# A third DRAM accumulator for the routed tiles, and the shared expert's weights split by ScalarE and VectorE

**Profiler page.** The page is one execution under the profiler, slowest core; times in us unless marked ns, Lnnn a source line. Parts: engine busy times, 40 slices in busy tenths (PEclk is TensorE's granted clock), DMA queues, the critical chain, the costliest instruction groups (busy, mean ns, idle before and its releaser), DMA issues. The chain is left out here.

```text
span 1383.6 us, 30939 instructions
## 1 busy us (share of the span) xinstructions
PE 1223.4 (88%) x7526; PEld 1041.7 (75%) x7526; DVE 1054.6 (76%) x2435; ACT 862.3 (62%) x3067; POOL 644.6 (47%) x438
## 2 busy tenths in 40 slices
PE   4369999999999999999999999997489957899991
PEld 2258888888888888888888888886367856788881
DVE  5857888888888888888888787784976548866662
ACT  1338888888888888888887888884123324433330
POOL 4524444444444444444444444441507747866662
PEclk7689999999999999999999999998599978999996
DMA  7042101011110101111000000000105455666667
GB/s 225 31 155 63 35 27 33 27 33 31 29 36 27 33 27 33 28 31 36 27 14 3 0 0 0 0 0 30 48 1 174 155 164 160 120 108 112 110 109 208
DMA packets 75075, 85.71 MB, mean 62 GB/s; under 512 B 14097, under 2 KB 69522, under 8 KB 74642
## 3 DMA queue, kind: packets, MB, share of 16 engines
q1 hardware_dynamic: 57346, 62.32, 15.2%
q0 software_dynamic: 14448, 19.31, 8.0%
q10 hardware_dynamic: 3232, 3.46, 0.7%
HBM read 61.57 MB, written 38.43 MB: 72 GB/s over the span
## 5 line engine op out<-in xcount | busy, mean ns | idle before, releaser
L1029 POOL TENSOR_TENSOR prob<-prob,inv 128x1024 f32<-128x1024 f32 x64 | 153.9, 2405 | 267.6 <-DVE inv L897 267.6
L787 ACT ACTIVATE prob<-psum,nmx,rstd_q 128x256 f32<-128x256 f32 (+1 forms) x512 | 255.3, 537 | 0.0
L653 PE MATMUL psum<-w_split,h_now 128*128 (+1 forms) x384 | 157.8, 411 | 8.7 <-DVE h_now L951 8.1
L1033 POOL TENSOR_TENSOR rstd<-ms_eps,half_const 128x4 f32<-128x4 f32 x64 | 88.6, 1384 | 162.1 <-DVE ms_eps L865 162.1
L1509 POOL DMA_INDIRECT acc<-y_out,xs_t x79 | 122.7, 1553 | 84.1 <-DMA acc<-y_out,xs_t 44.4
L767 ACT ACTIVATE squares<-qk_tok 128x128 f32<-128x128 f32 x512 | 152.2, 305 | 7.4 <-DVE qk_tok L858 7.2
L655 PE MATMUL psum<-w_split,h_now 128*128 (+1 forms) x384 | 152.1, 396 | 0.0
L654 PE MATMUL psum<-w_split,h_now 128*128 (+1 forms) x384 | 152.0, 396 | 0.0
L700 PEld LDWEIGHTS psum<-probT,v_ring 128*128 128x128 f32 x1024 | 120.7, 193 | 13.2 <-ACT probT L801 13.0
L700 PE MATMUL psum<-probT,v_ring 128*128 128x128 f32 x1024 | 128.5, 279 | 0.0
L653 PE MATMUL psum<-keys,qT 128*128 128x386 f32 x256 | 121.7, 476 | 0.0
(11 more groups left out here) (277 smaller groups left out, 3700.5 us busy)
## 6 DMA issues: line engine op xcount, KB each, us to landing
xs<-in_pads SPq DMA_DIRECT2D x45, 273.0 KB, 3.4
xs_t<-xs SPq DMA_DIRECT2D x79, 136.5 KB, 2.5
x_acc<-in_w_ex SPq DMA_DIRECT2D x9, 608.0 KB, 3.9
w_stage<-in_w_groups SPq DMA_DIRECT2D x48, 96.0 KB, 1.9
stage<-in_w_ex SPq DMA_DIRECT2D x7, 608.0 KB, 4.4
sh_raw<-in_w_sh SPq DMA_DIRECT2D x1, 2304.0 KB, 9.0
acc<-in_pads SPq DMA_DIRECT2D x1, 2176.0 KB, 10.1
x_acc<-in_x SPq DMA_DIRECT2D x2, 1024.0 KB, 14.4
```

Of the source, the lines that this page charges most:

```text
L653: t.matmul(out, lhs[1], rhs[0], start=start, stop=False)
L787: ins = a.activation(prob[:, h, lo:hi], psum[:, SC_BANK + h, lo:hi], ACT.Exp, bias=nmx[:, c, h:h + 1], scale=rstd_q[:, h:h + 1], accum_out ...
L1029: g.tensor_tensor(prob[:, :, at], prob[:, :, at], bc(inv[:, 0, :], 2, 2 * P), ALU.mult).then_inc(s["prob_ready"], 1)
L1033: g.tensor_tensor(rstd[:, 0, :], ms_eps[:, 0, :], half_const[:, 0:HG], ALU.pow).then_inc(s["rstd_ready"], 1)
```

**Timings so far.**

| | us |
|---|---|
| time, median of 3 (1384.79 to 1388.04) | 1385.86 |
| the profiled execution's own time | 1385.39 |
| its span | 1383.6 |
| PE busy | 1223.4 (88%) |
| DVE busy | 1054.6 (76%) |
| ACT busy | 862.3 (62%) |
| POOL busy | 644.6 (47%) |

**Reference program.**

```python
h = layernorm(x) * (1 + cb) + sb
probs = softmax(h @ router_w.T)                      # 16 experts
top_vals, top_idx = top_k(probs, 4)                  # normalised to sum 1 -> comb
y = einsum('eni,eih->enh', silu(h @ w_gate[e]) * (h @ w_up[e]), w_down[e])   # width 176
routed = einsum('enh,ne->nh', y, comb)
shared = silu(h @ sh_gate) * (h @ sh_up) @ sh_down   # width 704
out = x + gb * (routed + sigmoid(h @ sh_gate_w) * shared)
```

**Modification.** There are three accumulators in place of two: tile i adds into accumulator i % 3, accumulators 1 and 2 are set to zero during the attention, and at the end three are loaded and VectorE adds in two passes. The high part of the shared weights is now one ScalarE copy; the low part is made by VectorE in six slices (128 columns of each of the four gate and up blocks and 256 columns of down), two before the router's softmax and one after each of the first four shared-expert steps. TensorE waits for slice g before step g.

```diff
+NACC = 3
-        acc = [nc.dram_tensor(f"acc{b}", (S + P, HID), F32).ap() for b in range(2)]
+        acc = [nc.dram_tensor(f"acc{b}", (S + P, HID), F32).ap() for b in range(NACC)]
...
-                    sp.dma_start(acc[1].rearrange("(t p) n -> p t n", p=P), bc(pads[:, 0:HID], 1, NT + 1)).then_inc(filled, 16)
+                    for b in range(1, NACC):
+                        sp.dma_start(acc[b].rearrange("(t p) n -> p t n", p=P), bc(pads[:, 0:HID], 1, NT + 1)).then_inc(filled, 16)
...
+            def wait_added(eng, t):
+
+                eng.wait_ge(f[f"added{t % NACC}"], 16 * (t // NACC + 1))
...
                         if t >= NXS:
-                            sp.wait_ge(f[f"added{t % 2}"], 16 * ((t - NXS) // 2 + 1))
+                            wait_added(sp, t - NXS)
...
                     for n in range(NTG):
                         sp.dma_start(fin_a[:, n * TPG:(n + 1) * TPG, :], acc[0][n * TG:(n + 1) * TG, :].rearrange("(t p) n -> p t n", p=P)).then_inc(fin_in[n], 16)
+                        sp.dma_start(fin_c[:, n * TPG:(n + 1) * TPG, :], acc[2][n * TG:(n + 1) * TG, :].rearrange("(t p) n -> p t n", p=P)).then_inc(fin_in[n], 16)
...
-                        if g == 0:
-                            pe.wait_ge(f["sh_split"], 1)
+                        if g < NSH:
+                            pe.wait_ge(f["sh_split"], g + 1)
...
+                    act.wait_ge(f["sh_in"], 16)
+                    a.copy(w_sh[:, 0, :], sh_raw[:]).then_inc(f["sh_high"], 1)
...
-                    pool.wait_ge(f["sh_in"], 16)
-                    g.tensor_scalar(w_sh[:, 0, :], sh_raw[:], 1.0, 0.0, ALU.mult, ALU.add).then_inc(f["sh_high"], 1)
                     for half in range(2):
                         pool.wait_ge(f["var2"], half + 1)
                         rstd_half(half).then_inc(f["rstd2"], 1)
-                        if half == 0:
-                            pool.wait_ge(f["sh_high"], 1)
-                        c = slice(half * SH_COLS // 2, (half + 1) * SH_COLS // 2)
-                        ins = g.tensor_tensor(w_sh[:, 1, c], sh_raw[:, c], w_sh[:, 0, c].bitcast(F32), ALU.subtract)
-                    ins.then_inc(f["sh_split"], 1)
...
-                        if i >= 2:
-                            pool.wait_ge(f[f"added{i % 2}"], 16 * (i // 2))
-                        g.indirect_dma_start(acc[i % 2][:], bass.IndirectOffsetOnAxis(ap=xs_t[:, i % NXS, ROW - 1:ROW].bitcast(U32), axis=0),
-                                             y_out[:, i % NY, :], None, compute_op=ALU.add).then_inc(f[f"added{i % 2}"], 16)
+                        if i >= NACC:
+                            wait_added(pool, i - NACC)
+                        g.indirect_dma_start(acc[i % NACC][:], bass.IndirectOffsetOnAxis(ap=xs_t[:, i % NXS, ROW - 1:ROW].bitcast(U32), axis=0),
+                                             y_out[:, i % NY, :], None, compute_op=ALU.add).then_inc(f[f"added{i % NACC}"], 16)
...
+                    def sh_low(j):
+
+                        dve.wait_ge(f["sh_high"], 1)
+                        for lo, parts, width in ((j * P, 2 * KH, P), (2 * KH * SHW + j * HID, 1, HID)):
+                            def cols(t):
+                                if parts == 1:
+                                    return t[:, lo:lo + width]
+                                return t[:, 0:parts * SHW].rearrange("p (c n) -> p c n", c=parts)[:, :, lo:lo + width]
+                            ins = v.tensor_tensor(cols(w_sh[:, 1, :]), cols(sh_raw[:]), cols(w_sh[:, 0, :]).bitcast(F32), ALU.subtract)
+                        ins.then_inc(f["sh_split"], 1)
+
+                    sh_low(0)
+                    sh_low(1)
                     shift_logits()
                     softmax()
                     for g in range(NGT):
                         weigh(g)
+                        if g + 2 < NSH:
+                            sh_low(g + 2)
...
-                            dve.wait_ge(f[f"added{i % 2}"], 16 * ((i - NY) // 2 + 1))
+                            wait_added(dve, i - NY)
...
-                        dve.wait_ge(fin_in[n], 32)
+                        dve.wait_ge(fin_in[n], 48)
                         at_n = slice(n * TPG, (n + 1) * TPG)
+                        v.tensor_tensor(fin_b[:, at_n, :], fin_b[:, at_n, :], fin_c[:, at_n, :], ALU.add).then_inc(f["fin_half"], 1)
+                        dve.wait_ge(f["fin_half"], n + 1)
                         v.tensor_tensor(fin_a[:, at_n, :], fin_a[:, at_n, :], fin_b[:, at_n, :], ALU.add).then_inc(f["fin_ready"], 1)
```

More of the change, by code:

```diff
@@ L101, in build @@
         xs = nc.dram_tensor("xs", (2 * (NU - NT - 3) * P, ROW), F32).ap()
-        acc = [nc.dram_tensor(f"acc{b}", (S + P, HID), F32).ap() for b in range(2)]
+        acc = [nc.dram_tensor(f"acc{b}", (S + P, HID), F32).ap() for b in range(NACC)]
         filled = sem("filled")
-        NFILL = NU - NT - 3 + 2
+        NFILL = NU - NT - 3 + NACC
         def moments(chain, half):
@@ L1089, in build @@
             fin_b = at("fin_b", 16384, [P, NT, HID])
+            fin_c = at("fin_c", 32768, [P, NT, HID])
             y_tmp = ln_mod
@@ L1140, in build @@
                      "ex_in0 ex_in1 exr_in0 exr_in1 exr_in2 ex_high ex_low scattered h_turned h_high h_split gu_done silu_r_done act_done a_turned a_high a_split "
-                     "y_done w_ready y_ready added0 added1 fin_ready out_stored r_step pads_set")
+                     "y_done w_ready y_ready added0 added1 added2 fin_half fin_ready out_stored r_step pads_set")
             f = {n: sem("f_" + n, ff) for n in names.split()}
@@ L1212, in _ @@
                     out = d["out"].rearrange("(t p) n -> p t n", p=P)
-                    sp.wait_ge(f["added0"], 16 * (-(-NTILE // 2)))
-                    sp.wait_ge(f["added1"], 16 * (NTILE // 2))
+                    for t in range(NTILE - NACC, NTILE):
+                        wait_added(sp, t)
                     for n in range(NTG):
                         sp.dma_start(fin_a[:, n * TPG:(n + 1) * TPG, :], acc[0][n * TG:(n + 1) * TG, :].rearrange("(t p) n -> p t n", p=P)).then_inc(fin_in[n], 16)
+                        sp.dma_start(fin_c[:, n * TPG:(n + 1) * TPG, :], acc[2][n * TG:(n + 1) * TG, :].rearrange("(t p) n -> p t n", p=P)).then_inc(fin_in[n], 16)
                     for n in range(NTG):
@@ L1471, in _ @@
                             expert_high(i + 4)
-                    act.wait_ge(f["added0"], 16 * (-(-NTILE // 2)))
-                    act.wait_ge(f["added1"], 16 * (NTILE // 2))
+                    for t in range(NTILE - NACC, NTILE):
+                        wait_added(act, t)
                     for n in range(NTG):
@@ L1516, in _ @@
                         add_rows(i)
-                    pool.wait_ge(f["added0"], 16 * (-(-NTILE // 2)))
-                    pool.wait_ge(f["added1"], 16 * (NTILE // 2))
+                    for t in range(NTILE - NACC, NTILE):
+                        wait_added(pool, t)
                 @block.vector
@@ L1643, in positions @@
                     def positions():
+                        dve.wait_ge(f["sh_split"], NSH)
                         link(v.tensor_tensor(hot[:], bc(slot_of[:], 2, TOPK), bc(bc(jota, 1, NT), 3, E), ALU.is_equal))
```

**Effect.** The kernel now needs 0.96% less time.

The changed kernel takes 1374.13 us (median of 4, 1369.62 to 1375.89) against 1386.95 us for the kernel before (median of 4, one execution more than in the table of the time before, 1384.79 to 1388.57): ratio 0.9904, 95% interval 0.9874 to 0.9933. Over all traces of this study it begins between 960.9 and 964.7, in no order by the number of accumulators, so the fill of the third one under attention does not show.

The account below looks back on a forecast made before the run. Limits priced apart: VectorE's LayerNorm chain and slices -4.7, tile loop (TensorE nearly full, GpSimd earlier) -2.5, last add -2.8, exposed final load and addition +7.8; sum -2.2 us, 1383.7 us, range 1376 to 1390.

Parts of the forecast that it names:

- the tile loop: Tile loop: a third accumulator removes GpSimd's wait for the add two tiles back; TensorE busy 36.47 of 39 us; 2.5 us gained.
- The loop's beginning: Earlier part of the tile loop: GpSimd itself is full of weight splits there, beside the stretch where adds stand in the chain.
- VectorE held up by GpSimd: LayerNorm before the router: 4.88 and 6.45 us pieces are VectorE held by GpSimd's subtractions; about 9.3 us leave the chain.
- The slices on VectorE: Six slices at about 1.1 us: two fit nearly into the logits wait, four in the shared expert give back some 4.5 us.
- The end: After the last add: a third accumulator adds about 6.6 us of load and a 1.2 us VectorE pass per chunk, +7.8 us.
- The last add: End of the tile loop: the last add, 3.67 us, can go about 2.8 us sooner.
- The slower case that it named: Whole kernel: slices cost the stalls returned, loop stays with TensorE, longer final load shows, +5 us, 1391 us; slower 0.25.
- the other way that it named: Tile loop: it gains more than TensorE's idle time suggests; no size or separate chance given.

**Why the prediction was wrong.**

It forecast 1383.7 us; the change gave 1374.1, 12.8 us less than before. The mechanisms that it named all act. It failed in the size of one term, the tile loop, and more mildly in the others.

**The main cause: the third accumulator let the middle of the tile loop fall from about 2.46 to 2.27 us a tile.** With two accumulators each add waits for the add two tiles back: GpSimd waited 44.4 us in 31 waits for landings, and twice, in the chain of waits, the load of a tile's rows and TensorE behind it started on a landing, because the load needs a free buffer. With three, 2.5 us in 4 waits are left. The loop, from the first to the last scaled result, went from 207.9 to 196.7 us: 11.2 us, where 2.5 were forecast. With the third accumulator alone it took 195.9 us, with the split alone 208.4: the loop's gain is the accumulator's.

**The failed step: "TensorE is busy 36.47 of 39 us ... I give this 2.5 us."** The term of the loop was mis-sized: 2.5 us against 11.2 measured. It took TensorE's idle time in one 39 us stretch (2.53 us) for that of the whole loop. The four stretches from 1192 to 1355 us were idle for 2.53 + 1.63 + 2.27 + 3.19 = 9.6 us; after the change the same work (1049 matrix instructions for 1046) was idle for 2.4 us. And the busy share was read as a floor: busy time for that work fell too, from 153.4 to 150.6 us. The records of single matmuls kept their length, for example 47.7 us before and 47.8 us after summed over the first pass of gate and up; as the records overlap, short waits lie hidden in the time counted as busy. A better floor is the pace of a stretch without waits: 2.27 us a tile, and with half of the adds left out of the changed kernel it was 2.26, no shorter. Over the four stretches the mean went from 163 x 16 / 1046 = 2.49 to 153 x 16 / 1049 = 2.33 us a tile. The Trainium skill's page "Perfetto Trace Analysis", section "Identifying the Most-Contended Engine", says that matmul busy time is not a good measure of how close TensorE is to its peak; these traces agree (94% busy before, with 0.2 us a tile still to be had). The page's reason, that pipelined instructions look smaller in the trace, is not what misled here: the busy time looked fuller than it was.

**The loop's beginning: right.** The forecast gave it no gain, as GpSimd is full of weight splits there: nine tiles took 4.2 to 4.6 us each before and after.

**VectorE held up by GpSimd: right, and tested.** The forecast read the 4.88 and 6.45 us pieces of the LayerNorm as stalls under GpSimd's two subtractions, worth 9.3 us. With both subtractions put back on GpSimd, writing to a tile that nobody reads, the pieces were back at 4.79 and 6.45 us and the kernel took 1382.8 us against the changed kernel's 1374.1. VectorE's first shared-expert product, 52.3 us into the stage before, came 42.8 us into it after the change, 9.5 us sooner, and at 52.2 us with the subtractions put back. The Trainium skill's page "SBUF — State Buffer", section "SBUF: two separate sides", says that GpSimd and VectorE share one pair of ports as an exclusive lock, held for a whole instruction, and that a VectorE operation with two SBUF inputs falls under it beside a GpSimd operation that reads SBUF. The traces agree: a 128x8 subtraction of two SBUF inputs that takes 0.17 us took 4.79, to within 0.02 us of the end of GpSimd's 5.03 us. By the traces the same hold is left in the tile loop, which the forecast did not see: beside GpSimd's subtractions of experts' weights (2.8 to 3.4 us each) a VectorE operation of 0.16 us takes 2.3 to 3.3 us in nine tiles, in the changed kernel as before. No run tests this place, nor what taking them off GpSimd would give.

**The slices on VectorE: nearly right.** Forecast at 1.1 us each, 4.5 us for four on the path; measured at 0.94 us, 3.8 us for four. By VectorE's sixth shared-expert product the lead was 9.5 - 3.85 = 5.65 us; it had grown again to 6.9 us at the first routed result, where 4.7 were forecast. Where that last 1.25 us came from was not tried. With the split alone changed the kernel took 1377.1 us, 8.3 us less than before (interval about 4.9 to 10.9).

**The end: right in kind, a little too dear.** The forecast was +7.8 us for the load of a third accumulator and the second pass; from the last landing to the end it took 26.4 us against 20.2, +6.2. From the first issue to the last landing of the loads it was 20.5 against 14.8 us, +5.7 where 6.6 were forecast. The last add, forecast 2.8 us sooner after the last result, came 1.9 us sooner.

**The slower case that it named did not come.** There the loop stays with TensorE and only the longer final load shows, 5 us; but with two accumulators the adds, not TensorE, set the pace of the loop. What came is the other way that it named, that the loop gains more than TensorE's idle time suggests; it gave that no price.

**What to carry to other kernels.**

Where adds into one buffer must follow one another, compare the period that their landing allows (here about 4.9 us per two tiles) with the pace of the stretches that nothing holds up, and count the idle time over the whole loop; TensorE at 94% busy still took 8% off its time a tile. Look for short VectorE operations that take microseconds: here each GpSimd subtraction of 5 us beside a chain of VectorE operations with two SBUF inputs cost the chain nearly its full length, though no wait joins them. ScalarE took the copy and VectorE the rest, for 3.8 us where the stalls had cost 9.5. An extra accumulator is paid at the end: here 11.2 + 1.9 us gained for 6.2 us of load and addition.

**What was not expected of the hardware.**

That GpSimd's 4.03 us copy of 128x4608, a single SBUF input, held up nothing that ran beside it: while it ran (973.5 to 977.5 before), VectorE's additions with one PSUM input took 0.59 us as ever, where each two-input subtraction of 5 us cost VectorE nearly its length. No VectorE operation with two SBUF inputs ran beside the copy, so whether it would hold one is open. A small GpSimd operation held none: beside its 128x8 power (1.92 us, from 977.54 after), four VectorE operations with two SBUF inputs took 1.59 us, as without it. And that the adds' traffic did not slow TensorE: with half of it gone (one execution) the pace was 2.26 us a tile against 2.27.
